# Moving two scans and a decay of B behind y in VectorE's order of a mixer block

## The chip, the cores and the metric

The kernel runs on one core of a Trainium2 chip. A core has five engines that run their own instruction streams and wait for one another by semaphores: TensorE (matrix products, PE in the profile; its weight loads are PEld), VectorE (DVE), ScalarE (ACT), GpSimd (POOL) and SyncE (SP), which here only issues transfers. The metric is the device time of one execution in microseconds (us).

## The reference

The input is 2 x 1024 tokens of 512 numbers. The reference computes three steps, each with a layernorm ahead of it and added to its input:

```
x = x + 0.5 * ffn(layernorm(x))      # 8 experts of 512x512, the two best per token
x = x + mixer(layernorm(x))
x = x + 0.5 * ffn(layernorm(x))
```

The mixer is a state space layer. With H = 32 heads of P = 64 channels, G = 8 groups, S = 32 states:

```
zxbcdt = (x @ W_in + b_in) * mup                  # z, x, B, C, dt
xBC = silu(conv(xBC) + conv_b)                    # 4 taps per channel, causal
dt  = softplus(dt + dt_bias);  a = exp(-dt * exp(A_log))
state[t] = a[t] * state[t-1] + dt[t] * x[t] * B[t]
y = state . C + D * x
y = y * silu(z);  y = y / rms(y over a group) * norm_w
out = y @ W_out + b_out
```

## The kernel before

Three blocks of code follow each other: the first ffn, the mixer, the second ffn. The change is in the mixer. It works through 8 groups of 256 channels, and in each group through 4 blocks of 512 tokens (`tb` is 0 to 3; `half` is the block's place in its sequence of 1024 tokens, since two blocks make one). A block is cut in four chunks of 128 tokens. Blocks are pipelined: while block `b` is finished, VectorE and ScalarE prepare block `nx = b.plus(1)`. Loops over groups run on every engine at once; each engine has its own fixed order per block, written by hand (`vector_block`, `scalar_block`, `tensor_block`, `pool_block`, `sync_block`), and semaphores that count up tie them together. There is no scheduler: the order in the code is the order on the engine.

What VectorE does in a block, by line:

- `scan_decay(nx, c)` (L1334), one for each chunk c: a scan along the tokens that turns the decay factors `a_rep` (loaded by SyncE, each row broadcast over 128 partitions) into all decays inside the chunk, in `wts`. Both inputs, `a_rep` and `ident4`, lie in SBUF.
- `decay_b(nx, half)` (L1346): B of two chunks, times the decay to the chunk's end, into `b_dec`; needs the scans of the two chunks.
- `weigh(nx, half)` (L1357): the decays of two chunks times the products of C and B; needs the same scans. TensorE's first products of the next block (L1061) wait for it.
- `chunk_state` (L1374, L1376): the state from chunk to chunk, when TensorE has made its products (L1074).
- `finish_y` (L1395, L1400): D*x is added to y from PSUM, then the product with silu(z). It waits for TensorE's products across chunks (L1091). In blocks with half 0 the state of the last chunk stands ahead of it.
- `convolve(nx, j)` (L1312), three instructions each: the taps of the next block's x.
- `split_y_lo` (L1308): the low part of y for the exact product.
- `mean_square` (L1363): the variance, from TensorE's sums (L1099). GpSimd makes the power -1/2 of it (`root`, L1456), which `add_out` needs.
- `add_out(b, i)` (L1386): output tile i times that root, added to `xres`. Tile 3 is added in the next block's turn.
- `split_w_lo` (L1294) and `split_wo_lo` (L1301): low parts of the next group's weights, in blocks 2, 3 and 0 of a group.

TensorE's block: products inside chunks (L1061), state products (L1074), one tile of the next block's input product (L1035), products across chunks (L1091), three more input tiles, sums of squares (L1099), the turning of x (L1047, when ScalarE's silu of the second half of the taps is made, L1233), and four output tiles (L1116). Output tiles 0 and 3 use the same bank of PSUM, so tile 3 waits for `add_out(b, 0)`. GpSimd's block: C of a block ahead times its decay (L1443), the addition of the squares (L1450), the power (L1456). SyncE loads for the block after next in a fixed order: rows 0 to 2 of `a`, each when the scan that still uses its place is done, then ten transfers of B, g, C and decays (L1502 to L1507), then row 3 of `a`; the new group's weights lie between them in some blocks.

Of the kernel before, what the change touches and what calls it, by code (L numbers as in the profile page):

```python
# [107 lines left out]
def build(nc, hidden, w_in, b_in, conv_w, conv_b, a_log, d_param, dt_bias, norm_w, w_out, b_out,  # L108
          mup, gate_w, expert_w, expert_b, out):
    ctx = ExitStack()  # L110
    with ctx:
# [855 lines left out]
        def next_weights(b):  # L967

            return At(b.g, b.k // NQ * NQ + NQ)
# [170 lines left out]
        def slot_of(i):  # L1140
            return w_raw[:, i % 2, :, :]
# [149 lines left out]
        def split_w_lo(dve, b, i):  # L1291
            dve.wait_ge(w_hi_made, b.in_group(IN_TILES, i + 1))
            dve.sem_inc(waited, 1)
            nc.vector.tensor_tensor(w_grp[LO][:, i, :, :], slot_of(i), w_grp[HI][:, i, :, :].bitcast(F32), ALU.subtract  # L1294
                                    ).then_inc(w_split, 1)
# [32 lines left out]
        def scan_decay(dve, b, c):  # L1328

            dve.wait_ge(a_in[c], b.count(16, 16))  # L1330
            if not b.first:
                dve.wait_ge(intra_done, b.count(QT, c + 1 - QT))
            dve.sem_inc(waited, 1)
            nc.vector.tensor_tensor_scan(wts[:, c, :], a_rep[:, c, :], ident4[:], 0.0, ALU.mult, ALU.add).then_inc(scan_done, 1)  # L1334

        def decay_b(dve, b, half):

            if half == 0:
                dve.wait_ge(blk_in[b.par], b.in_parity(BLK_LOADS * 16))
                if not b.first:  # L1340
                    dve.wait_ge(p_done, b.count(1))
            dve.wait_ge(scan_done, b.count(QT, 2 * half + 2))
            dve.sem_inc(waited, 1)
            both = slice(2 * half, 2 * half + 2)
            last = wts[:, both, :].rearrange("p c (h t) -> p c h t", h=GH)[:, :, :, P - 1:P]
            nc.vector.tensor_tensor(b_dec[:, both, :].rearrange("p c (h n) -> p c h n", h=GH),  # L1346
                                    b_tok[:, b.par, :].rearrange("p (c n) -> p c n", c=QT)[:, both, None, :].to_broadcast([P, 2, GH, NS]),
                                    last.to_broadcast([P, 2, GH, NS]), ALU.mult).then_inc(dec_ready, 1)
# [16 lines left out]
        def chunk_state(dve, b, c):  # L1365

            if c == 0:
                dve.wait_ge(p_done, b.count(1, 1))
            else:
                dve.wait_ge(state_ready, b.count(QT - 1, c))  # L1370
            dve.sem_inc(waited, 1)
            made = banks[4][:, c * P:c * P + 2 * HD]
            if b.half == 0 and c == 0:
                ins = nc.vector.tensor_copy(state[:, 1, :], made)  # L1374
            else:
                ins = nc.vector.scalar_tensor_tensor(state[:, (c + 1) % QT, :], state[:, c, :], e_ring[:, b.par, c * P + P - 1:c * P + P], made,  # L1376
                                                     ALU.mult, ALU.add)
            ins.then_inc(state_ready if c < QT - 1 else carried, 1)

        def add_out(dve, b, i):  # L1380

            dve.wait_ge(out_done, b.count(QT, i + 1))
            if i == 0:
                dve.wait_ge(rs_ready, b.count(1, 1))
            row = xres[:, b.tb * QT + i, :]
            nc.vector.scalar_tensor_tensor(row, out_banks_of[i][:], rs_grp[:, b.par, i:i + 1], row, ALU.mult, ALU.add).then_inc(out_added, 1)  # L1386
# [15 lines left out]
        def vector_block(dve, st, b):  # L1402
            nx = b.plus(1)
            if not b.first:
                add_out(dve, b.plus(-1), QT - 1)
            if not b.last:
                scan_decay(dve, nx, 0)
            for c in range(QT - 1):
                chunk_state(dve, b, c)
            if b.tb == 0:  # L1410
                split_wo_lo(dve, b)
            if weights_change(b, NQ - 1):
                split_w_lo(dve, next_weights(b), ZA)
                split_w_lo(dve, next_weights(b), ZB)
            if not b.last:
                scan_decay(dve, nx, 1)
                scan_decay(dve, nx, 2)
                decay_b(dve, nx, 0)
            finish_y(dve, b)
            if weights_change(b, NQ - 2):  # L1420
                split_w_lo(dve, next_weights(b), XA)
            if not b.last:
                convolve(dve, st, nx, 0)
                convolve(dve, st, nx, 1)
            split_y_lo(dve, b)
            if not b.last:
                scan_decay(dve, nx, 3)
                weigh(dve, nx, 0)
            mean_square(dve, b)
            if weights_change(b, NQ - 2):  # L1430
                split_w_lo(dve, next_weights(b), XB)
            add_out(dve, b, 0)
            if not b.last:
                decay_b(dve, nx, 1)
                weigh(dve, nx, 1)
            add_out(dve, b, 1)
            add_out(dve, b, 2)
# [484 lines left out]
```

## Time and profile before

| | |
|---|---|
| time, three runs | 1418.70, 1423.32, 1416.38 us, median 1418.7 |
| profiled execution | 1423.64 us, span of its instructions 1421.8 us |
| TensorE busy | 1180.3 us, 83% of the span |
| VectorE busy | 1039.2 us, 73% |
| ScalarE busy | 532.0 us, 37% |
| GpSimd busy | 331.0 us, 23% |
| 128 scans (L1334) | 152.3 us |
| 192 taps (L1312) of the mixer's x | 168.5 us |

The span is that of the instructions; the execution's own time is a little longer. The mixer's 32 blocks run from about 404 us to about 1178 us. TensorE's matrix products are pipelined, so one of 0.39 us starts 0.23 us after the last, and where a stage ends is best read from the start of the next. A row that joins several instructions gives the start of the first and the time until the last one's end.

### The profile page before, as it was taken

The page shows a single profiled execution, that of the slowest core. Times are in us where ns is not written, and L with a number is a line of the kernel's source. Part 1 is how long each engine was busy: PE and PEld are TensorE (multiplying, and loading weights), DVE is VectorE, ACT ScalarE, POOL GpSimd, SP SyncE. Part 2 cuts the span into 40 slices and gives each one's busy share as a digit, 9 for nine tenths or more (in the row PEclk, how much of TensorE's full clock was granted, in tenths as well). Part 3 has the DMA queues.
Part 4 walks back from the last instruction along what each step waited for, and adds up shares of the span by engine and source line. Part 5 has one row for each costly group of instructions (what it writes and reads, how often), then busy time and mean ns, then how long its engine had stood idle before and what let it go on. Part 6 is the DMA issues. An engine that isn't in the chain of part 4 may idle for free. (4 is left out here: it accounts for less than half of the span.)

```text
span 1421.8 us, 26048 instructions
## 1 busy us (share of the span) xinstructions
PE 1180.3 (83%) x7619; PEld 972.2 (68%) x7620; DVE 1039.2 (73%) x1632; ACT 532.0 (37%) x1200; POOL 331.0 (23%) x315
## 2 busy tenths in 40 slices
PE   5757993189579999999999899999999977589980
PEld 5646883167458777777777787777777767568870
DVE  6652334997778999899989889998898865533336
ACT  2401110156744545545444535454544431111110
POOL 1044661350011111111121111111111113046640
PEclk9999997599779999999999899999999985579995
DMA  9469446215572432543334325324434206934449
GB/s 358 178 265 402 166 162 219 93 45 178 150 212 78 119 89 70 120 110 70 111 88 101 87 70 129 86 72 114 107 76 114 62 1 266 384 112 164 164 136 354
DMA packets 111937, 209.17 MB, mean 147 GB/s; under 512 B 13710, under 2 KB 40954, under 8 KB 107542
## 3 DMA queue, kind: packets, MB, share of 16 engines
q1 hardware_dynamic: 96832, 150.86, 34.6%
q0 software_dynamic: 14784, 57.68, 11.4%
q8 instruction: 22, 0.36, 0.1%
q14 instruction: 21, 0.17, 0.0%
q10 hardware_dynamic: 278, 0.10, 0.0%
HBM read 145.67 MB, written 62.91 MB: 147 GB/s over the span
## 5 line engine op out<-in xcount | busy, mean ns | idle before, releaser
L1035 PE MATMUL bank<-xn_hi,w_hi 128*128 128x512 f32 x512 | 207.9, 406 | 12.8 <-DVE w_lo L1294 12.8
L1035 PE MATMUL bank<-xn_lo,w_hi 128*128 128x512 f32 x512 | 200.8, 392 | 0.0
L1035 PE MATMUL bank<-xn_hi,w_lo 128*128 128x512 f32 x512 | 200.8, 392 | 0.0
L1116 PE MATMUL bank<-wo_hi,y_both 128*128 128x512 f32 x512 | 178.0, 420 | 0.0
L692 DVE TENSOR_TENSOR mix_y_sb<-bank,mix_eb 128x512 f32<-128x512 f32 x78 | 53.9, 691 | 169.4 <-issue 97.6
L1312 DVE SCALAR_TENSOR_TENSOR x_c<-x_raw,par,x_c 128x512 f32<-128x512 f32 x192 | 168.5, 892 | 10.6
L1334 DVE TENSOR_TENSOR_SCAN wts<-a_flat,ident 128x512 f32<-128x512 f32 x128 | 152.3, 1211 | 4.7 <-DMA a_flat<-a_rows 4.7
L1450 POOL TENSOR_TENSOR z_c<-z_c 128x512 f32<-128x512 f32 x32 | 48.5, 1516 | 431.5 <-ACT z_c L1254 431.5
L533 ACT CAST mix_xg_T_hi<-bank 128x512 fp32r<-128x512 f32 x78 | 45.8, 587 | 259.9 <-PE bank L471 259.9
L480 PE MATMUL bank<-mix_w_hi,mix_xg_T_hi 128*128 x312 | 131.2, 421 | 11.4 <-issue 11.4
L1386 DVE SCALAR_TENSOR_TENSOR xres<-bank,rs_grp,xres 128x512 f32<-128x512 f32 x128 | 91.2, 745 | 48.7 <-PE bank L1116 25.6
L480 PE MATMUL bank<-mix_w_hi,mix_xg_T_lo 128*128 x312 | 124.2, 398 | 0.0
L480 PE MATMUL bank<-mix_w_lo,mix_xg_T_hi 128*128 x312 | 123.7, 396 | 0.0
L1035 PEld LDWEIGHTS bank<-xn_hi,w_hi 128*128 128x128 f32 x512 | 97.0, 189 | 38.1 <-DVE w_lo L1294 13.2
L1116 PEld LDWEIGHTS bank<-wo_hi,y_both 128*128 128x128 f32 x512 | 104.5, 204 | 22.6 <-DVE xres L1386 0.5
L558 POOL DMA_INDIRECT mix_xg<-xn_rows,mix_table x78 | 78.0, 1000 | 174.8 <-DVE mix_place L663 96.4
L1243 ACT ACTIVATE x_tok<-bank,dt_tok 128x64 f32<-128x64 f32 x512 | 108.6, 363 | 12.8 <-PE bank L1047 12.6
L1035 PEld LDWEIGHTS bank<-xn_hi,w_lo 128*128 128x128 f32 x512 | 96.8, 189 | 20.7
L1035 PEld LDWEIGHTS bank<-xn_lo,w_hi 128*128 128x128 f32 x512 | 97.1, 190 | 18.5
L1116 PE MATMUL bank<-wo_lo,y_both 128*128 128x512 f32 x256 | 105.5, 412 | 0.0
L552 POOL DMA_INDIRECT pair_rows<-mix_y_sb,mix_place x78 | 77.3, 991 | 60.2 <-DVE mix_y_sb L692 51.6
L1357 DVE TENSOR_TENSOR wts<-wts,g_in 128x1024 f32<-128x1024 f32 x64 | 77.5, 1211 | 4.8
(239 smaller groups left out, 2162.4 us busy)
## 6 DMA issues: line engine op xcount, KB each, us to landing
a_flat<-a_rows SPq DMA_DIRECT2D x128, 256.0 KB, 3.7
mix_w_raw<-pair_rows SPq DMA_DIRECT2D x16, 1024.0 KB, 12.9
w_raw<-in_L_attn_W_in_dram SPq DMA_DIRECT2D x36, 256.0 KB, 3.7
mix_w_raw<-in_L_ffn_expert_w_dram SPq DMA_DIRECT2D x8, 1024.0 KB, 11.6
xn_rows<-mix_xn SPq DMA_DIRECT2D x8, 1024.0 KB, 13.9
w_parts_hi<-mix_w_hi SPq DMA_DIRECT2D x8, 1024.0 KB, 19.4
w_parts_lo<-mix_w_lo SPq DMA_DIRECT2D x8, 1024.0 KB, 22.0
g_rows<-g_stage SPq DMA_DIRECT2D x16, 512.0 KB, 3.2
```

Source lines behind the costliest of these rows:

```text
L480: last = nc.tensor.matmul(out_banks[u][:], m.xg_T[px][:, u, k, :], m.w[pw][:, ds(e * KD + k * D, D)], start=(k == 0 and n == 0), stop=(k = ...
L552: nc.gpsimd.indirect_dma_start(pair_rows[:, :], bass.IndirectOffsetOnAxis(m.place[:, n:n + 1], 0), m.y_sb[:, n % U, :], None).then_inc(m.y ...
L558: nc.gpsimd.indirect_dma_start(m.xg[:, n % U, :], None, xn_rows[:, :], bass.IndirectOffsetOnAxis(m.table[:, n:n + 1], 0)).then_inc(m.xg_in ...
L692: nc.vector.tensor_tensor(m.y_sb[:, u, :], out_banks[u][:], m.eb[:, ds(e, D)], ALU.add).then_inc(m.y_ready, 1)
L1035: last = nc.tensor.matmul(banks[i % 2][:], w_grp[pw][:, i, k, :], xn[px][:, k, b.tb * BLK:(b.tb + 1) * BLK], start=(k == 0 and n == 0), st ...
L1116: last = nc.tensor.matmul(out_banks_of[i][:], y_part[py][:, j, i * P:(i + 1) * P], wo[pw][:, j, :], start=(j == 0 and n == 0), stop=(j == ...
L1243: last = nc.scalar.activation(x_tok[:, c, h * HD:(h + 1) * HD], half_banks[c // 2][:, first:first + HD], ACT.Copy, scale=dt_tok[:, ds(b.gr ...
L1312: ins = nc.vector.scalar_tensor_tensor(dst, src[:, k:k + BLK], w[k], dst, ALU.mult, ALU.add)
L1334: nc.vector.tensor_tensor_scan(wts[:, c, :], a_rep[:, c, :], ident4[:], 0.0, ALU.mult, ALU.add).then_inc(scan_done, 1)
L1357: nc.vector.tensor_tensor(w, w, g, ALU.mult).then_inc(wts_ready, 1)
L1386: nc.vector.scalar_tensor_tensor(row, out_banks_of[i][:], rs_grp[:, b.par, i:i + 1], row, ALU.mult, ALU.add).then_inc(out_added, 1)
L1450: nc.gpsimd.tensor_tensor(z_c[:, b.par, 0, :], z_c[:, b.par, 0, :], z_c[:, b.par, 1, :], ALU.add).then_inc(sq_added, 1)
```

## The change

Of the four scans of the next block, scans 1 and 2 and the first half of `decay_b` stood ahead of `finish_y`, and scan 3 behind the split of y. Now only scan 1 is ahead of `finish_y`; the first half of `decay_b` and scan 2 follow the split of y, and scan 3 follows the mean square (and the split of a weight tile in block 2). Nothing else moves on any engine, and no wait or semaphore count changes.

```diff
             if not b.last:
                 scan_decay(dve, nx, 1)
-                scan_decay(dve, nx, 2)
-                decay_b(dve, nx, 0)
             finish_y(dve, b)
...
             split_y_lo(dve, b)
             if not b.last:
-                scan_decay(dve, nx, 3)
+                decay_b(dve, nx, 0)
+                scan_decay(dve, nx, 2)
                 weigh(dve, nx, 0)
             mean_square(dve, b)
             if weights_change(b, NQ - 2):
                 split_w_lo(dve, next_weights(b), XB)
+            if not b.last:
+                scan_decay(dve, nx, 3)
             add_out(dve, b, 0)
```

VectorE's row in the first block of the mixer, before the change (scans are `wts<-a_flat,ident`, the decays of B `b_dec<-b_tok,wts`, y is `x_c<-x_c,par,bank`, then its product with z):

```order
239 L1301 SCALAR_TENSOR_TENSOR wo_lo<-w_raw,par,wo_hi 128x512 x2
240 L1334 SCALAR_TENSOR_TENSOR wts<-a_flat,ident 128x512 x2
241 L1346 TENSOR_TENSOR b_dec<-b_tok,wts 128x256
242 L1376 SCALAR_TENSOR_TENSOR state<-state,e_ring,bank 128x128
243 L1395 SCALAR_TENSOR_TENSOR x_c<-x_c,par,bank 128x512 x2
244 L1400 TENSOR_TENSOR x_c<-x_c,z_c 128x1024
```

The same place now:

```order
239 L1301 SCALAR_TENSOR_TENSOR wo_lo<-w_raw,par,wo_hi 128x512 x2
240 L1334 SCALAR_TENSOR_TENSOR wts<-a_flat,ident 128x512
241 L1376 SCALAR_TENSOR_TENSOR state<-state,e_ring,bank 128x128
242 L1395 SCALAR_TENSOR_TENSOR x_c<-x_c,par,bank 128x512 x2
243 L1400 TENSOR_TENSOR x_c<-x_c,z_c 128x1024
```

One scan and the decays of B are gone from the stretch ahead of y. Further on in the same block, before the change, from the split of y (`y_both`) to the later `add_out`s (`xres`); `v_grp` is the mean square:

```order
246 L1308 TENSOR_TENSOR y_both<-x_c,y_both 128x1024
247 L1334 SCALAR_TENSOR_TENSOR wts<-a_flat,ident 128x512
248 L1357 TENSOR_TENSOR wts<-wts,g_in 128x1024
249 L1363 TENSOR_SCALAR v_grp<-bank 128x4
250 L1386 SCALAR_TENSOR_TENSOR xres<-bank,rs_grp,xres 128x512
251 L1346 TENSOR_TENSOR b_dec<-b_tok,wts 128x256
252 L1357 TENSOR_TENSOR wts<-wts,g_in 128x1024
```

And now:

```order
245 L1308 TENSOR_TENSOR y_both<-x_c,y_both 128x1024
246 L1346 TENSOR_TENSOR b_dec<-b_tok,wts 128x256
247 L1334 SCALAR_TENSOR_TENSOR wts<-a_flat,ident 128x512
248 L1357 TENSOR_TENSOR wts<-wts,g_in 128x1024
249 L1363 TENSOR_SCALAR v_grp<-bank 128x4
250 L1334 SCALAR_TENSOR_TENSOR wts<-a_flat,ident 128x512
251 L1386 SCALAR_TENSOR_TENSOR xres<-bank,rs_grp,xres 128x512
252 L1346 TENSOR_TENSOR b_dec<-b_tok,wts 128x256
253 L1357 TENSOR_TENSOR wts<-wts,g_in 128x1024
```

The decays and one scan stand behind the split of y, and another scan has come between the mean square and the first `add_out`.

## Rows read from the trace of the kernel before

**Rows 1.** TensorE, VectorE and the clock over six whole groups (stretch, its us, then busy us)

```profile
507.08:1086.40 579.32, 552.22 (x3985) 448.89 (x3984) 519.13 (x675) 285.50 (x708) 92.52 (x72) 0.97 0.37 95
```

**Rows 2.** VectorE in order of time (start us, us, line, out<-in, count [idle before <-releaser])

```profile
586.55 1.40 DVE L1395 SCALAR_TENSOR_TENSOR x_c<-x_c,par,bank 128x512 f32<-128x512 f32 x2
...
610.90 1.40 DVE L1395 SCALAR_TENSOR_TENSOR x_c<-x_c,par,bank 128x512 f32<-128x512 f32 x2
...
703.25 2.33 DVE L1334 TENSOR_TENSOR_SCAN wts<-a_flat,ident 128x512 f32<-128x512 f32 x2
...
705.50 0.40 DVE L1346 TENSOR_TENSOR b_dec<-b_tok,wts 128x256 f32<-128x256 f32 x1
...
706.08 1.40 DVE L1395 SCALAR_TENSOR_TENSOR x_c<-x_c,par,bank 128x512 f32<-128x512 f32 x2
...
718.88 0.75 DVE L1386 SCALAR_TENSOR_TENSOR xres<-bank,rs_grp,xres 128x512 f32<-128x512 f32 x1 [1.32 <-POOL rs_grp L1456]
...
719.55 0.76 DVE L1346 TENSOR_TENSOR b_dec<-b_tok,wts 128x256 f32<-128x256 f32 x1
...
729.61 1.40 DVE L1395 SCALAR_TENSOR_TENSOR x_c<-x_c,par,bank 128x512 f32<-128x512 f32 x2 [0.25 <-PE bank L1091]
...
752.67 1.40 DVE L1395 SCALAR_TENSOR_TENSOR x_c<-x_c,par,bank 128x512 f32<-128x512 f32 x2
...
766.37 0.75 DVE L1386 SCALAR_TENSOR_TENSOR xres<-bank,rs_grp,xres 128x512 f32<-128x512 f32 x1 [1.00 <-POOL rs_grp L1456]
...
777.89 1.39 DVE L1395 SCALAR_TENSOR_TENSOR x_c<-x_c,par,bank 128x512 f32<-128x512 f32 x2
```

**Rows 3.** TensorE in order of time, starts of stages in groups 0 to 7

```profile
427.89 1.97 PE L1047 MATMUL bank<-ident,x_c 128*128 128x128 f32 x8 [0.22 <-ACT x_c L1233]
...
702.82 0.94 PE L1091 MATMUL bank<-c_ring,state 64*128 64x128 f32 x12
...
714.91 1.97 PE L1047 MATMUL bank<-ident,x_c 128*128 128x128 f32 x8 [1.03 <-ACT x_c L1233]
...
722.72 1.97 PE L1061 MATMUL bank<-wts,x_tok 128*64 128x128 f32 x32
...
728.15 1.16 PE L1091 MATMUL bank<-c_ring,state 64*128 64x128 f32 x16
...
738.88 1.09 PE L1047 MATMUL bank<-ident,x_c 128*128 128x128 f32 x8 [0.25 <-ACT x_c L1233]
...
745.39 1.97 PE L1061 MATMUL bank<-wts,x_tok 128*64 128x128 f32 x32
...
762.12 1.09 PE L1047 MATMUL bank<-ident,x_c 128*128 128x128 f32 x8 [1.03 <-ACT x_c L1233]
...
768.77 1.97 PE L1061 MATMUL bank<-wts,x_tok 128*64 128x128 f32 x32
...
1103.39 1.97 PE L1047 MATMUL bank<-ident,x_c 128*128 128x128 f32 x8 [1.03 <-ACT x_c L1233]
```

**Rows 4.** GpSimd and VectorE in order of time, three places where they meet

```profile
717.74 1.02 POOL L1456 TENSOR_TENSOR rs_grp<-v_grp,minus_half 128x4 f32<-128x4 f32 x1 [4.97 <-DVE v_grp L1363]
...
764.70 0.68 DVE L1294 TENSOR_TENSOR w_lo<-w_raw,w_hi 128x512 fp32r<-128x512 f32 x1
...
764.96 1.29 POOL L1456 TENSOR_TENSOR rs_grp<-v_grp,minus_half 128x4 f32<-128x4 f32 x1 [4.97 <-DVE v_grp L1363]
...
772.96 1.29 POOL L1443 TENSOR_TENSOR c_ring<-c_ring,e_ring 128x512 f32<-128x512 f32 x1 [6.71 <-DMA e_ring<-e_rows]
...
773.07 1.72 DVE L1294 TENSOR_TENSOR w_lo<-w_raw,w_hi 128x512 fp32r<-128x512 f32 x1
```

**Rows 5.** The same view as rows 1, of one stretch from L1047 to L1061

```profile
714.90:722.70 7.80, 7.79 (x32) 6.44 (x32) 6.33 (x9) 4.02 (x17) 2.28 (x2) 0.82 0.37 101
```

**Rows 6.** SyncE's queue in order of time: issues of loads

```profile
701.02 5.14 SPq L1492 DMA_DIRECT2D a_flat<-a_rows  x3
...
766.32 0.33 SPq L1502 DMA_DIRECT2D b_tok<-b_rows  x1
```

## The prediction

> **What bounds the kernel now.** I read the busy table first, then the mixer cut at the first product of a block (L1061), then one group in order of time on VectorE, TensorE and GpSimd. The mixer runs 32 blocks, eight groups (one per group of channels) of four (one per time block, which I call block 0 to 3 of a group). Six whole groups take 579.32 us, 96.55 each [rows 1]. In them TensorE is busy 552.22 and VectorE 519.13 us, so neither is idle long, and what counts is the loop between them. It runs: y is finished on VectorE (the pair at L1395; call its start F), then the product with z, the six taps, silu on ScalarE, the turning of x on TensorE (L1047), the four output tiles (L1116), the next block's L1061, one input tile, the products across chunks (L1091), and y again.
>
> The rows give the pieces. F to L1047 is 8.83 us (706.08 to 714.91) in block 0, 9.27 (729.61 to 738.88) in block 1, 9.45 (752.67 to 762.12) in block 2 [rows 2, 3]. In all three TensorE waited there for silu (1.03, 0.25, 1.03), so an earlier F brings L1047 forward. L1047 to the next L1061 is 6.51 (738.88 to 745.39), 6.65 in block 2 (762.12 to 768.77). L1061 to L1091 is 5.43 (722.72 to 728.15), and from L1091 to F 1.46 where VectorE waits for it (729.61, idle 0.25); in blocks 0 and 2 it is 0.94 + 0.30 + 0.26, the last for the chunk state that stands ahead of y, together 1.50. So TensorE's loop, F to F, is 8.83 + 6.51 + 5.43 + 1.46 = 22.23 for block 0 to 1; 9.27 + 6.51 + 5.43 + 1.50 = 22.71 for 1 to 2; 9.45 + 6.65 + 5.43 + 1.46 = 22.99 for 2 to 3; for 3 to 0 I take block 1's 22.71. VectorE's own loop is as long: 23.53 (706.08 to 729.61) less 0.25 of waiting on TensorE is 23.28; 23.06 (to 752.67); 25.22 (to 777.89), of which 1.04 is a split held up by GpSimd (1.72 against 0.68) [rows 2, 4]; and 24.35 (586.55 to 610.90) for 3 to 0, with wo's split in it.
>
> TensorE's clock adds to this. The stretch from L1047 to L1061 took 7.80 us at a mean granted clock of 0.82, so partly at 1.2 for 2.4 GHz [rows 5], and 6.51 elsewhere. Twelve of the 31 such stretches were long, the first at 427.89, the last at 1103.39 [rows 3], by 1.3 to 2.6 us (I take 1.6): 19 us in all, 2.4 a group. Each began behind an idle time of 1.03 or more at L1047 or at the sum of squares (L1099) ahead of it; none began behind 0.25. Five were behind block 0, five behind block 2, two behind block 3.
>
> **The change, part by part.** Nothing is added or taken away; VectorE's work per block is the same.
>
> *In front of y* one scan and the decays of B's first half go: 1.12 + 0.32 = 1.44 us (the scans from 703.25, two in 2.33 with 0.08 of overlap; L1346 at 705.50, and F at 706.08 with 0.26 for the chunk state between) [rows 2]. What that buys is bounded by TensorE: y's products ended 703.76 in block 0, so VectorE came (706.08 - 0.26 - 703.76 - 0.30) = 1.76 late and all 1.44 count; in block 1 it waited, 0 counts; in block 2 (L1061 at 745.39, + 5.43 + 1.50 = 752.32) it was 0.35 late; in block 3 (768.77 + 5.43 + 1.46 = 775.66 for 777.89) 2.2, so all 1.44 [rows 2, 3]. Gain by this term alone 3.2 a group, 26 us. The question is how much comes back.
>
> *Behind the split of y* the decays and scan 2 take the place of scan 3, so the mean square comes 0.32 later after F.
>
> *Between the mean square and add_out(0)* VectorE idled 1.32, from 717.56 to 718.88, while GpSimd's power, started 717.74, ran 1.02 us [rows 2, 4]. Scan 3 (1.13) now stands there. Either it lies in that idle time and costs nothing, or it holds GpSimd up. The power starts 0.18 behind the mean square's end, and by then scan 3 is running, since VectorE begins an instruction 0.08 before the last one's end. The rows show how VectorE's instructions with both inputs in SBUF stand beside GpSimd's: the split at 764.70 (0.68) made the power take 1.29 for 1.02, to 766.25, which puts its true start at 765.23, 0.15 before the split's end; the other way round, C's scaling from 772.96 (1.29) made the split at 773.07 take 1.72 for 0.68 [rows 4], and B's decays take 0.76 for 0.40 (719.55, 705.50) [rows 2]. A scan has two SBUF inputs too (a_rep, ident4), but none of the 128 scans met a GpSimd instruction in this trace. Bounds: 0 if a scan lets GpSimd by; if not, scan 3 (1.21 long) holds the port from 717.48 to 0.15 before its end, 718.54, and the power starts there for 717.74: 0.80. I take 0.80, by the nearest rows.
>
> The Trainium skill (SBUF — State Buffer, Who interferes with whom) has a rule against this change: a VectorE instruction with two SBUF inputs and a GpSimd instruction that reads SBUF share a port as an exclusive lock, and whichever starts first keeps it for its whole length. By that rule it is 0.80; rows 4 agree for splits, and no row shows it of a scan.
>
> *What add_out(0) releases.* Output tile 3 uses the bank of tile 0. In block 2 add_out(0) ended at 766.37 + 0.75 = 767.12, 5.00 behind L1047, and the stretch's 6.65 for 6.51 says that tile 3 waited 0.14 for it. In block 0 it ended (719.63) 4.72 behind L1047, so there 4.86 - 4.72 = 0.14 is slack. Add_out(0) is now 0.32 + 0.80 = 1.12 later after F; TensorE's loop grows by 0.98. In block 2 the split of w goes first, then the power, then scan 3 behind the power (issued 765.31, port free 766.25): add_out(0) at 767.2 for 766.37, 0.85 + 0.32 = 1.17 later, with no slack.
>
> *The tail.* In VectorE's loop 1.44 goes in front and 1.12 comes behind: -0.32 a block. Queued behind the waiting add_out(0) are decays and weights of the second half (TensorE wants them some 2 us later, so free), two more add_outs and scan 0.
>
> *Queues passed.* SP's load of a's row 2 waits for scan 2, and the ten loads of the block after next stand behind it; now they start after the taps. Block loads took 6.64 us from the first issue (766.32) until GpSimd could scale C (772.96) [rows 4, 6]; the load of row 2 was issued by 706.16, 0.58 behind its scan's end, and I allow 0.4 for the next issue [rows 6]. So C is scaled (1.29) 1.13 + 0.58 + 0.4 + 6.64 = 8.8 us after scan 2's start, a block ahead of its use: no wait. But scan 0 starts there as well: scan 2 and weights 2.3, mean square to add_out(0) 2.2, four add_outs at 0.67, decays and weights 1.7 give 8.9. If GpSimd is first, scan 0 loses 1.05, less the 0.36 that L1346 loses to it now [rows 2]: +0.7 on VectorE's loop in blocks 0, 1 and 3. It is a coin's toss; I take half.
>
> **Sum.** Larger loop of the two, without collision: 0 to 1 max(22.23 + 0.98, 23.28 - 0.32) = 23.2; 1 to 2 max(22.71 + 0.98, 23.06 - 0.32) = 23.7; 2 to 3 max(22.99 + 1.17, 25.22 - 1.04 - 0.32) = 24.2; 3 to 0 max(23.7, 24.35 - 0.32) = 24.0: 95.1 a group. With it the first becomes 23.7 and the last 24.7: 96.3. Half and half: 95.7. Slow clock: the waits at L1047 behind blocks 2 and 3 shrink from 1.03 to about 0.7, so I let their seven long stretches go and keep five, 1.0 a group. 96.7 against 96.55 now: 0.15 a group, 1.2 over eight. From the profiled execution's 1423.64 (span 1421.8) that is 1424.8; that execution lies 4.9 above the median 1418.7, so the forecast is **1420**, no change. Its own range: no collision -3, collision everywhere +6, clock from none slow (-8) to as now (+11), not all at once: 1406 to 1434.
>
> **Rivals.**
> *A, the scan lets GpSimd by.* Then add_out(0) is only 0.32 later (0.39 in block 2), the idle 1.32 is filled, and the loops are 22.4, 22.9, 23.4 and 24.35 - 1.44 + 0.32 = 23.2: 91.9, with 0.5 of slow clock 92.4; 4.15 less times 8 is -33, so 1385. For it: no row shows a scan in the way. Against: every two-input instruction seen was.
> *B, the new wait slows the clock.* A wait of 1 us ahead of tile 3 in each of 32 blocks is as long as those that stood ahead of the slow stretches. If each is followed by 1.3 us lost (7.80 for 6.51), that is 41.6 for 19 now, less up to 3 if no collision: +20, so 1439. It decides from the point where more than some 17 of 31 blocks have a slow stretch. Against: tile 3's wait lies between full 512-column products, where now it lies by L1099's and L1047's short ones, and no row has such a wait.
> *C, no part of it matters:* VectorE waits for y in every block already at the new order and tile 3 has more slack than I read; 1419, told from the forecast by the wait ahead of tile 3.
>
> **Chances.** Forecast 0.60, A 0.17, B 0.15, C 0.08. A measurement tells 0.5%, 7 us. Faster: A, and 0.3 of the forecast, 0.35. Slower: B, and 0.15 of the forecast, 0.24. Same 0.41. The range leaves out the larger part of A and half of B: 1391 to 1436.
>
> **What would show it.** Right: F waits for L1091 in blocks 0 and 1; the power (L1456) takes about 2 us instead of 1.02, or starts 1.1 after the mean square; add_out(0) still idles about 1 us behind scan 3; TensorE waits on xres (L1386) ahead of tile 3; the wait at L1047 falls below 1.03 in blocks 2 and 3. Wrong: the power still takes 1.02 beside a running scan (A), granted clock in the six groups below the 0.97 of now (B), scan 0 at 2.3 us in most blocks (the toss lost).

## The result: 0.4% faster, and where it came from

The kernel after takes 1413.18 us (median of 11 runs, 1411.22 to 1415.89), the kernel before 1419.77 (11 runs, 1416.38 to 1425.71): a ratio of 0.9956, with an interval of 0.9941 to 0.9971. The forecast was 1420, and the range held the time. The change is worth 6.6 us, some 0.8 in each of the eight groups, where I had said no change.

The profiled execution of after took 1413.18 us, its span is 1411.5. First its six whole groups, in the columns of [rows 1] (stretch, its length, then busy us of TensorE, its weight loads, VectorE, ScalarE and GpSimd, granted clock, DMA share, GB/s):

```profile
504.46:1076.88 572.42, 542.12 (x3985) 435.75 (x3984) 520.08 (x674) 283.14 (x708) 116.75 (x72) 1.00 0.36 96
```

572.42 us, 95.40 a group for 96.55. The granted clock rose from 0.97 to 1.00, and TensorE's busy time fell by 10 us for the same 3985 records, since fewer products ran at the lower clock. VectorE's busy time is the same; GpSimd's rose by 24.23 us. What lies behind both changes is what the rest of this document is about.

VectorE in one group of after, the rows that answer to [rows 2] (start, us, line, out<-in, count, idle before and its releaser):

```profile
701.36 1.40 DVE L1395 SCALAR_TENSOR_TENSOR x_c<-x_c,par,bank 128x512 f32<-128x512 f32 x2
710.46 0.41 DVE L1346 TENSOR_TENSOR b_dec<-b_tok,wts 128x256 f32<-128x256 f32 x1
713.05 0.15 DVE L1363 TENSOR_SCALAR v_grp<-bank 128x4 f32<-128x4 f32 x1
713.12 1.21 DVE L1334 TENSOR_TENSOR_SCAN wts<-a_flat,ident 128x512 f32<-128x512 f32 x1
715.26 0.75 DVE L1386 SCALAR_TENSOR_TENSOR xres<-bank,rs_grp,xres 128x512 f32<-128x512 f32 x1 [0.93 <-POOL rs_grp L1457]
715.93 0.42 DVE L1346 TENSOR_TENSOR b_dec<-b_tok,wts 128x256 f32<-128x256 f32 x1
...
719.61 2.23 DVE L1334 TENSOR_TENSOR_SCAN wts<-a_flat,ident 128x512 f32<-128x512 f32 x1
...
724.55 1.41 DVE L1395 SCALAR_TENSOR_TENSOR x_c<-x_c,par,bank 128x512 f32<-128x512 f32 x2 [0.35 <-PE bank L1091]
...
748.25 1.40 DVE L1395 SCALAR_TENSOR_TENSOR x_c<-x_c,par,bank 128x512 f32<-128x512 f32 x2
...
772.59 1.41 DVE L1395 SCALAR_TENSOR_TENSOR x_c<-x_c,par,bank 128x512 f32<-128x512 f32 x2
...
796.27 1.40 DVE L1395 SCALAR_TENSOR_TENSOR x_c<-x_c,par,bank 128x512 f32<-128x512 f32 x2
```

GpSimd in the same group (L1457 is the power, L1444 C's scaling; each is one line further down than before):

```profile
713.38 1.76 POOL L1457 TENSOR_TENSOR rs_grp<-v_grp,minus_half 128x4 f32<-128x4 f32 x1 [4.52 <-DVE v_grp L1363]
719.48 1.28 POOL L1444 TENSOR_TENSOR c_ring<-c_ring,e_ring 128x512 f32<-128x512 f32 x1 [4.33 <-DMA e_ring<-e_rows]
...
760.94 2.37 POOL L1457 TENSOR_TENSOR rs_grp<-v_grp,minus_half 128x4 f32<-128x4 f32 x1 [5.31 <-DVE v_grp L1363]
769.02 1.30 POOL L1444 TENSOR_TENSOR c_ring<-c_ring,e_ring 128x512 f32<-128x512 f32 x1 [5.72 <-DMA e_ring<-e_rows]
...
791.51 2.01 POOL L1444 TENSOR_TENSOR c_ring<-c_ring,e_ring 128x512 f32<-128x512 f32 x1 [4.76 <-DMA e_ring<-e_rows]
```

TensorE in the same group:

```profile
710.21 1.09 PE L1047 MATMUL bank<-ident,x_c 128*128 128x128 f32 x8 [0.24 <-ACT x_c L1233]
...
716.07 0.50 PE L1116 MATMUL bank<-wo_hi,y_both 128*128 128x512 f32 x1 [0.65 <-DVE xres L1386]
...
717.67 1.97 PE L1061 MATMUL bank<-wts,x_tok 128*64 128x128 f32 x32
...
757.77 1.09 PE L1047 MATMUL bank<-ident,x_c 128*128 128x128 f32 x8 [0.96 <-ACT x_c L1233]
...
764.23 0.50 PE L1116 MATMUL bank<-wo_hi,y_both 128*128 128x512 f32 x1 [1.26 <-DVE xres L1386]
765.82 1.97 PE L1061 MATMUL bank<-wts,x_tok 128*64 128x128 f32 x32
```

And one line of the table of waits of after:

```profile
PE bank L1116 <- DVE xres L1386: 22.7, 29, 1.3
```

What to see. The power takes 1.76 where it took 1.02, because scan 3 runs beside it, and VectorE still idles 0.93 behind scan 3. From y's start to add_out(0) it is 13.90 (701.36 to 715.26) where it was 12.80 (706.08 to 718.88, [rows 2]). TensorE pays for it ahead of tile 3, a wait that before did not have: L1047 to L1061 is 7.46 (710.21 to 717.67), 6.51 before. That is the price. The gain is in the first and the last lines: y to y is 23.19, 23.70, 24.34 and 23.68, together 94.91. And TensorE waits at L1047 for only 0.24 where it waited 1.03.

Read from the first L1061 of one group to that of the next, four of the six groups take 94.91 to 94.96, the other two 96.75 and 95.96. Only the 96.75 has a stretch of slow clock in it, worth 0.69. What both have is C's scaling ahead of scan 0 at the end of block 3, so that scan 0 takes 2.29 and 2.27, and y to y there is 24.77 and 24.69 for 23.70. The group of 95.96, at full clock throughout, and its scaling and scan 0:

```profile
980.92:1076.88 95.96, 90.23 (x665) 72.39 (x664) 87.22 (x114) 47.27 (x118) 19.47 (x12) 1.00 0.34 95
...
982.78 1.29 POOL L1444 TENSOR_TENSOR c_ring<-c_ring,e_ring 128x512 f32<-128x512 f32 x1 [4.37 <-DMA e_ring<-e_rows]
982.88 2.27 DVE L1334 TENSOR_TENSOR_SCAN wts<-a_flat,ident 128x512 f32<-128x512 f32 x1
```

### The profile page after: what moved, and what is told of

Its sections match the earlier page's. It is cut to its first block and busy times, and to the rows that moved or that the text cites. A ratio compares the mean times of both kernels' runs of the same rounds, so it can differ in the third digit from the quotient of the medians.

```text
span 1411.5 us, 26048 instructions
## 1 busy us (share of the span) xinstructions
PE 1164.7 (83%) x7619; PEld 953.5 (68%) x7620; DVE 1044.4 (74%) x1632; ACT 529.2 (37%) x1200; POOL 361.2 (26%) x315
## 5 line engine op out<-in xcount | busy, mean ns | idle before, releaser
L1334 DVE TENSOR_TENSOR_SCAN wts<-a_flat,ident 128x512 f32<-128x512 f32 x128 | 167.0, 1306 | 3.6 <-DMA a_flat<-a_rows 3.6
L1116 PEld LDWEIGHTS bank<-wo_hi,y_both 128*128 128x128 f32 x512 | 98.3, 192 | 54.6 <-DVE xres L1386 35.0
L1035 PEld LDWEIGHTS bank<-xn_hi,w_hi 128*128 128x128 f32 x512 | 96.7, 189 | 38.1 <-DVE w_lo L1294 13.3
L1451 POOL TENSOR_TENSOR z_c<-z_c 128x512 f32<-128x512 f32 x32 | 44.0, 1374 | 295.5 <-ACT z_c L1254 295.5
L1444 POOL TENSOR_TENSOR c_ring<-c_ring,e_ring 128x512 f32<-128x512 f32 x32 | 50.4, 1576 | 242.4 <-DMA e_ring<-e_rows 242.4
L1116 PE MATMUL bank<-wo_lo,y_both 128*128 128x512 f32 x256 | 101.5, 397 | 0.0
L1457 POOL TENSOR_TENSOR rs_grp<-v_grp,minus_half 128x4 f32<-128x4 f32 x32 | 60.0, 1874 | 152.1 <-DVE v_grp L1363 152.1
## 6 DMA issues: line engine op xcount, KB each, us to landing
mix_w_raw<-in_L_ffn_expert_w_dram SPq DMA_DIRECT2D x8, 1024.0 KB, 11.7
```

What stands on the lines that cost most here:

```text
L1035: last = nc.tensor.matmul(banks[i % 2][:], w_grp[pw][:, i, k, :], xn[px][:, k, b.tb * BLK:(b.tb + 1) * BLK], start=(k == 0 and n == 0), st ...
L1116: last = nc.tensor.matmul(out_banks_of[i][:], y_part[py][:, j, i * P:(i + 1) * P], wo[pw][:, j, :], start=(j == 0 and n == 0), stop=(j == ...
L1444: nc.gpsimd.tensor_tensor(c_ring[:, b.par, :], c_ring[:, b.par, :], e_ring[:, b.par, :], ALU.mult).then_inc(cdec_made, 1)
L1457: nc.gpsimd.tensor_tensor(rs_grp[:, b.par, :], v_grp[:], minus_half[:, 0:QT], ALU.pow).then_inc(rs_ready, 1)
```

## Experiments

I read a block's length as the time from one start of L1061 to the next, and call the time from L1047 to the next L1061 a stretch, a slow one where it is longer because part of it ran at the lower clock. The ratios are against the kernel before, run on the same chip between them. My theory after the result had three parts: a running scan keeps GpSimd's power waiting; what y gains in front, tile 3 loses behind; and what is left of the gain is TensorE's clock, which slows behind fewer blocks. The rival for the last part was that the two-input split of w, which GpSimd's C scaling held up in the kernel before, is what went away.

**TensorE's waits filled, nothing moved.** The kernel before, with four more products of 512 columns ahead of L1047 where TensorE waits for silu:

```
+        def fill(pe, b, n):
+            pe.wait_ge(tok_ready, b.count(QT))
+            for i in range(n):
+                nc.tensor.matmul(banks[2][:], xn[HI][:, i % KD, 0:P], xn[HI][:, i % KD, 0:BLK], start=True, stop=True)
...
+                if b.tb != 1:
+                    fill(pe, nx, 4)
                 turn_x(pe, nx)
```

> The kernel before, with four extra products of 512 columns (0.9 us) on TensorE ahead of the turning of x (L1047) in blocks 0, 2 and 3 of a group, where it waits 1.03 to 1.15 for silu; their result is overwritten. Clock theory (the change gained because TensorE's slow stretches went from 12 to 2, and its new order costs some 1.4 us a group at full clock): the slow stretches nearly go here as well, by 8 x 2 us and more, so 1400 to 1407, ratio about 0.988, faster than the changed kernel. Rival, y comes earlier and that is the gain, the clock is a bystander: the same as before or a little slower, ratio 0.998 to 1.003, slow stretches or not.

Measured: 1414.72 us, ratio 0.9976 (0.9961 to 0.9991). The six groups:

```profile
504.35:1076.78 572.43, 558.19 (x4058) 447.23 (x4057) 521.58 (x673) 286.23 (x708) 93.51 (x72) 1.00 0.37 96
```

Of twelve slow stretches two are left: the first (7.10 for 7.93) and one behind block 3 (7.79, from 974.24). The clock theory had 0.988 for this, and it missed: 0.9976 is just beside the 0.998 of its rival. Four of the six groups take 95.2 to 95.35, no less than the 95.14 that a group of the kernel before takes with one slow stretch: block 3 now takes 25.0 where it was 23.42. VectorE's row (its lines are 7 further down in this kernel, so L1301 is the split of w) and GpSimd's:

```profile
769.44 2.35 DVE L1301 TENSOR_TENSOR w_lo<-w_raw,w_hi 128x512 fp32r<-128x512 f32 x2
...
769.36 1.29 POOL L1450 TENSOR_TENSOR c_ring<-c_ring,e_ring 128x512 f32<-128x512 f32 x1 [6.75 <-DMA e_ring<-e_rows]
```

In before VectorE waits 0.70 for TensorE's state products (L1074, at 676.71) behind the slow stretch of block 2, which puts it off far enough for C's scaling to be over when the splits come; without it they collide, as they did where [rows 4] were taken. So a group of before has either the slow stretch (block 2 of 24.85 for 23.38) or a block 3 longer by 1.6 with the collision in it, and taking away one brings the other. By this run a full-clock group of before, with the collision, is 95.3 long; one of after is 94.9, or 95.96 where scan 0 is held up.

**Scan 3 alone moved.** The kernel before, with only the last edit of the change:

```
             split_y_lo(dve, b)
             if not b.last:
-                scan_decay(dve, nx, 3)
                 weigh(dve, nx, 0)
             mean_square(dve, b)
...
+            if not b.last:
+                scan_decay(dve, nx, 3)
             add_out(dve, b, 0)
```

> The kernel before with scan 3 alone moved between the mean square and add_out(0); scan 2 and the first decays stay in front of y. Port theory (a running scan keeps GpSimd's power waiting): the power takes 1.76 instead of 1.02; but the mean square comes 1.13 earlier after F, so add_out(0) begins about 0.3 earlier after F than before, and a group costs about 2 us less: ratio 0.988 to 0.992, better than the whole change. Rival, the front of y is what pays: nothing or slower, ratio 0.998 or more, since y is as late as before.

Measured: 1407.10 us, ratio 0.9924 (0.9902 to 0.9946). The power takes 1.76 to 1.78 in 24 blocks, but the mean square comes one scan earlier, so that add_out(0) is 12.45 behind y (612.44 to 624.89) for 12.80, and L1047 to L1061 stays 6.50. A group with no slow stretch takes 92.9 to 93.0, and the mean of the six is 94.04 for 95.40 in after: one part of the change does more than the whole.

**The front of y alone.** The kernel after, with scan 3 back ahead of the mean square:

```
                 scan_decay(dve, nx, 2)
                 weigh(dve, nx, 0)
+                scan_decay(dve, nx, 3)
             mean_square(dve, b)
...
-            if not b.last:
-                scan_decay(dve, nx, 3)
             add_out(dve, b, 0)
```

> The changed kernel with scan 3 ahead of the mean square: the front of y alone. Theory: add_out(0) is then 0.32 + 1.13 later after F than before, later than the change has it by 0.3, the power takes 1.02 again, tile 3 waits about 1.2 to 1.3 in each block: ratio 1.000 to 1.006 to before (slow clock decides within that). Rival, an earlier y pays by itself: ratio 0.995 or less.

Measured: 1429.17 us, ratio 1.0073 (1.0052 to 1.0093). The rows of one block, VectorE, GpSimd, TensorE:

```profile
707.39 1.40 DVE L1395 SCALAR_TENSOR_TENSOR x_c<-x_c,par,bank 128x512 f32<-128x512 f32 x2
...
721.78 0.75 DVE L1386 SCALAR_TENSOR_TENSOR xres<-bank,rs_grp,xres 128x512 f32<-128x512 f32 x1 [1.31 <-POOL rs_grp L1456]
...
720.64 1.02 POOL L1456 TENSOR_TENSOR rs_grp<-v_grp,minus_half 128x4 f32<-128x4 f32 x1 [6.43 <-DVE v_grp L1363]
...
722.58 0.50 PE L1116 MATMUL bank<-wo_hi,y_both 128*128 128x512 f32 x1 [1.01 <-DVE xres L1386]
```

The ratio is a little above the 1.006 that I had as the most. The power is 1.02 again, but add_out(0) is 14.39 behind y (14.28 in four of the six blocks 0), and tile 3 waits 1.01. L1047 to L1061 is 7.82, a group 97.0 to 98.0. What was taken from ahead of y came back behind it, and cost more than it gave. From block 0 to 1 and from 1 to 2 VectorE waits for TensorE's L1091 (1.34 ahead of y at 828.72, 0.63 ahead of the chunk state at 852.51), so there TensorE's loop bounds the block, which runs from y over add_out(0) to tile 3. From block 2 to 3 and from 3 to 0 it waits for little but GpSimd's power (1.00 and 1.31), so there its own loop does.

**The scan without the second SBUF input.** The kernel after, with scan 3's second input read from PSUM:

```
-                scan_decay(dve, nx, 3)
+                scan_decay(dve, nx, 3, True)
...
-            nc.vector.tensor_tensor_scan(wts[:, c, :], a_rep[:, c, :], ident4[:], 0.0, ALU.mult, ALU.add).then_inc(scan_done, 1)
+            nc.vector.tensor_tensor_scan(wts[:, c, :], a_rep[:, c, :], banks[4][:] if psum else ident4[:], 0.0, ALU.mult, ALU.add).then_inc(scan_done, 1)
```

> The changed kernel with the second input of scan 3 read from PSUM (bank 4) instead of ident4 in SBUF, which makes the decays of chunk 3 wrong: the same length and place, but one SBUF input. Port theory: the power takes 1.02 again and starts 0.33 behind the mean square, add_out(0) comes 0.8 earlier, tile 3 waits 0.2 for 0.94: three us a group less, 1385 to 1392, ratio 0.977 to 0.982. Rival, the power is held by something else (its semaphore, VectorE being busy at all): 1.76 stays, and the ratio is that of the change, 0.9956.

Measured: 1393.78 us, ratio 0.9824 (0.9804 to 0.9844), just above the range that I had. VectorE and GpSimd:

```profile
709.65 0.15 DVE L1363 TENSOR_SCALAR v_grp<-bank 128x4 f32<-128x4 f32 x1
709.72 1.21 DVE L1334 TENSOR_TENSOR_SCAN wts<-a_flat,bank 128x512 f32<-128x512 f32 x1
711.12 0.75 DVE L1386 SCALAR_TENSOR_TENSOR xres<-bank,rs_grp,xres 128x512 f32<-128x512 f32 x1 [0.19 <-POOL rs_grp L1457]
...
709.98 1.02 POOL L1457 TENSOR_TENSOR rs_grp<-v_grp,minus_half 128x4 f32<-128x4 f32 x1 [4.53 <-DVE v_grp L1363]
```

The same scan, as long (1.21), at the same place, and the power beside it takes 1.02 (1.04 in the first block), but for the seven blocks in which a split of w stands beside it (1.29 or 1.30). L1047 to L1061 is 6.70 for 7.45, and a group is 92.54 to 92.57 with no slow stretch. Between this kernel and after stands only where the scan's second input lies, so the second input in SBUF is what costs the power its 0.74, and it is worth some 19 us (0.9956 against 0.9824). The Trainium skill (SBUF — State Buffer, Who interferes with whom) has it so: with at most one SBUF input, outside its two-port modes, a VectorE instruction does not contend with GpSimd; with two it contends with a GpSimd instruction that reads SBUF, over a shared port that is an exclusive lock. The trace agrees for scans now: 1.76 against 1.02.

**Fill, and C's scaling out of the way.** The first experiment, with GpSimd's C scaling put behind its power:

```
-            if not b.last:
-                decay_c(pool, b.plus(1))
             add_squares(pool, b)
             root(pool, b)
+            if not b.last:
+                decay_c(pool, b.plus(1))
```

> The kernel before with the four filling products, and with GpSimd's scaling of C moved behind its power in the same block, so that it no longer waits for a load and no longer meets the weights' splits in block 3. In the run with the filling products alone the slow stretches were gone, but block 3 took 25.0 us for 23.4, because GpSimd's scaling held the first split (1.7 for 0.68) in every group. Theory (slow clock and that collision stand in for each other, 1.6 us a group each, and the filling bought little because it traded one for the other): both gone, 23.4 to 23.8 in block 3, 1.2 to 1.6 us a group under the filling products alone: 1401 to 1407, ratio 0.987 to 0.991. Rival (the time of a group is set by VectorE's work and does not care): 0.996 to 0.999, as with the filling products alone.

Measured: 1412.01 us, ratio 0.9947 (0.9927 to 0.9967). The splits take 1.29 for two, no collision, and block 3 takes 24.34 for 25.0. The rest of block 3's excess stayed, so a full-clock group is 94.6 and not the 93.5 that the sum of the four shortest blocks of before had let me expect. Three slow stretches came back as well (8.13 behind block 0, from 709.84, 8.11 and 8.08 behind block 3). The expectation missed: the collision explains 0.7 of a group, not 1.6. The other 0.9 of block 3 is no loss that could be taken away: in a full-clock group of this run (651 to 701 us) VectorE waits for nothing but the power (0.99 in block 2, 1.31 in block 3), so its own loop, 24.52 and 24.60 from y to y in blocks 2 and 3, is the length. The 23.42 of before was short because its L1061 had started late, behind the slow stretch.

**Decays into the idle time, the rest as before.** Scan 2 stays ahead of y; both decays of B stand behind the mean square, both weighings behind add_out(0):

```
                 scan_decay(dve, nx, 2)
-                decay_b(dve, nx, 0)
             finish_y(dve, b)
...
                 scan_decay(dve, nx, 3)
-                weigh(dve, nx, 0)
             mean_square(dve, b)
...
+            if not b.last:
+                decay_b(dve, nx, 0)
+                decay_b(dve, nx, 1)
             add_out(dve, b, 0)
             if not b.last:
-                decay_b(dve, nx, 1)
+                weigh(dve, nx, 0)
                 weigh(dve, nx, 1)
```

> The kernel before with its scans as they were, but both decays of B (0.4 us each) behind the mean square and both weighings behind add_out(0). Port theory: an instruction of 0.4 us instead of a scan of 1.2 behind the mean square lets GpSimd's power start some 0.2 later at most, the weighing (1.12) no longer stands ahead of the mean square, so add_out(0) comes about 1 us earlier after F and tile 3 does not wait; F comes 0.3 earlier. Loops of TensorE alone: some 92 us a group at full clock, ratio 0.976 to 0.985. Rival (what gains is only the earlier y): 0.997, the 0.3 us of the decays in the blocks where y waits for VectorE.

Measured: 1403.05 us, ratio 0.9854 (0.9815 to 0.9894), with runs from 1389.80 to 1407.54. A group without a slow stretch takes 92.21, the mean of the profiled execution is 93.87, and its slow stretches are behind blocks 0 and 3. The spread goes with the clock: the two shortest runs, 1389.80 and 1393.02, had a mean granted clock of 0.923 and 0.924, the other four, 1402.93 to 1407.54, had 0.911 to 0.917. That is 10 to 18 us within one kernel.

**The same with the front of the change.** Here the two come together: one scan ahead of y as in after, scans 2 and 3 ahead of the mean square, decays behind it, weighings behind add_out(0). Against the kernel after:

```
             split_y_lo(dve, b)
             if not b.last:
-                decay_b(dve, nx, 0)
                 scan_decay(dve, nx, 2)
-                weigh(dve, nx, 0)
+                scan_decay(dve, nx, 3)
             mean_square(dve, b)
...
             if not b.last:
-                scan_decay(dve, nx, 3)
+                decay_b(dve, nx, 0)
+                decay_b(dve, nx, 1)
             add_out(dve, b, 0)
             if not b.last:
-                decay_b(dve, nx, 1)
+                weigh(dve, nx, 0)
                 weigh(dve, nx, 1)
```

> The changed kernel's front of y (scan 2 behind it too), scans 2 and 3 ahead of the mean square, both decays behind it and both weighings behind add_out(0). Port theory: as the run above but with one more scan ahead of the mean square: some 93 to 94 us a group, ratio 0.985 to 0.993; the earlier y is worth less than what the scan costs add_out(0). Rival (the earlier y pays by itself): better than the run above.

Measured: 1388.29 us (1387.37 to 1391.74), ratio 0.9785 (0.9763 to 0.9806), well ahead of both kernels. Its six groups:

```profile
501.80:1054.29 552.49, 533.77 (x3985) 436.17 (x3984) 511.10 (x673) 282.49 (x708) 104.93 (x72) 1.00 0.35 100
```

VectorE and GpSimd in one block:

```profile
693.53 1.40 DVE L1395 SCALAR_TENSOR_TENSOR x_c<-x_c,par,bank 128x512 f32<-128x512 f32 x2
...
702.85 2.33 DVE L1334 TENSOR_TENSOR_SCAN wts<-a_flat,ident 128x512 f32<-128x512 f32 x2
705.10 0.13 DVE L1363 TENSOR_SCALAR v_grp<-bank 128x4 f32<-128x4 f32 x1
705.15 0.74 DVE L1346 TENSOR_TENSOR b_dec<-b_tok,wts 128x256 f32<-128x256 f32 x2
706.56 0.75 DVE L1386 SCALAR_TENSOR_TENSOR xres<-bank,rs_grp,xres 128x512 f32<-128x512 f32 x1 [0.66 <-PE bank L1116]
...
705.41 1.03 POOL L1457 TENSOR_TENSOR rs_grp<-v_grp,minus_half 128x4 f32<-128x4 f32 x1 [4.95 <-DVE v_grp L1363]
```

The two decays (0.74 together) lie in the idle time and the power beside them takes 1.03. Add_out(0) is 13.03 behind y, 0.87 less than in after, L1047 to L1061 is 6.51, and there is no slow stretch in the six groups: 92.08 a group. My expectation missed: I had 93 to 94 a group and a time behind the run above, and the rival's "better than the run above" is what came. At full clock the two are level, 92.08 and 92.21, although add_out(0) is 13.03 behind y here and 11.7 there; L1047 to L1061 is 6.5 in both, so the earlier add_out(0) bought tile 3 nothing more. So most of the 15 us between the medians goes with the clock: this kernel's five runs, at 0.923 to 0.925, took 1387.37 to 1391.74, and the two runs of the kernel above at such a clock took 1389.80 and 1393.02.

**A longer two-input instruction in the idle time.** The decays let the power by and the scan did not. Is it the scan, or its length? The kernel before, with the first weighing (1.20 us, an ordinary two-input instruction like the decays) in scan 3's place:

```
                 scan_decay(dve, nx, 3)
-                weigh(dve, nx, 0)
             mean_square(dve, b)
...
+            if not b.last:
+                weigh(dve, nx, 0)
             add_out(dve, b, 0)
```

> The kernel before with one step moved: the first weighing of B (1.20 us, a plain two-input VectorE instruction, both inputs in SBUF) goes from ahead of the mean square to between the mean square and the first add_out, where scan 3 stands in the kernel after. If every VectorE instruction with two inputs in SBUF holds GpSimd's power as scan 3 did (1.76 for 1.02), this run is like the one with scan 3 alone moved there: power 1.7 to 1.8, add_out(0) within 0.2 us of where it is now after y's start, ratio 0.990 to 0.994. If only the scan does it (in two other runs the two decays of B, 0.40 each and of the same form as the weighing, stood beside the power and it took 1.03), the power takes 1.02, add_out(0) comes 0.2 to 0.5 us behind the weighing's end or earlier than now, and the ratio is 0.983 to 0.989.

Measured: 1406.46 us, ratio 0.9932 (0.9912 to 0.9953).

```profile
642.48 0.13 DVE L1363 TENSOR_SCALAR v_grp<-bank 128x4 f32<-128x4 f32 x1
642.53 1.21 DVE L1357 TENSOR_TENSOR wts<-wts,g_in 128x1024 f32<-128x1024 f32 x1
644.74 0.75 DVE L1386 SCALAR_TENSOR_TENSOR xres<-bank,rs_grp,xres 128x512 f32<-128x512 f32 x1 [1.00 <-POOL rs_grp L1457]
...
642.78 1.83 POOL L1457 TENSOR_TENSOR rs_grp<-v_grp,minus_half 128x4 f32<-128x4 f32 x1 [3.05 <-DVE v_grp L1363]
```

The weighing holds the power as the scan does, 1.83 in 24 blocks: it is not the scan's form. Add_out(0) is 12.50 behind y in most blocks 0, 0.3 earlier than in before, where I had within 0.2. The power ends 1.02 behind the moment 0.15 before the weighing's end (643.74 - 0.15 + 1.02 = 644.61), the figure the prediction took from a split. With the decays, the first one's end less 0.15 (705.15 + 0.40 - 0.15) is 705.40, and the power started at 705.41: it had nothing to wait for. The power had then started ahead of the second decay, and yet the two decays took 0.74, so the power did not hold the second one up, as C's scaling holds up B's decays (0.76 for 0.40, [rows 2]). Here the trace does not bear out a lock for the length of the first instruction, and why stays open.

**The kernel before, a second profile.** To see how much the slow stretches scatter between executions:

> The kernel before once more, for a second profile. If the slow stretches of TensorE's clock are a matter of the order of work, they are the same twelve, in the same blocks; if they vary from run to run, the count differs, and the profiled execution's 4.9 us over the median is explained by it. The span lies between 1414 and 1424.

Measured: 1422.94 us, mean of six groups 96.12 (576.71 us, clock 0.97) for 96.55. It has 13 slow stretches for 12: six behind block 2 (of seven), five behind block 0, two behind block 3. In the six groups there are nine in either profile. Against this execution after gains 0.72 a group, 5.8 us over eight; against the first 1.15, 9.2 us. The runs' medians differ by 6.6.

## Why the prediction was wrong, step by step

I had 96.7 a group where 95.40 was measured. Two terms are wrong: the slow clock, 1.0 taken and 0.1 measured, which is most of it, and the sum at full clock, 95.7 taken and 95.3 measured.

*y starts earlier, and VectorE waits for TensorE from block 0 to 1 and from 1 to 2.* Right: in the group shown y waits for L1091 in block 1 (0.35), and in block 2 the chunk state ahead of it does (0.28). The sum also had TensorE's loop the larger from block 2 to 3, and there VectorE waits for no product.

*Scan 3 holds the port, power 0.80 late.* Right: add_out(0) is 2.21 behind the mean square (713.05 to 715.26) for 1.47 (717.41 to 718.88), so 0.74. The mean square of before:

```profile
717.41 0.15 DVE L1363 TENSOR_SCALAR v_grp<-bank 128x4 f32<-128x4 f32 x1
```

In block 2, behind the split, the power took 2.37. The PSUM run shows the cause, and rival A (the scan lets GpSimd by, 1385) is refuted: with a scan that does let it by, the time was 1393.78.

*Tile 3 waits, TensorE's loop 0.98 longer (1.17 in block 2).* Right: 7.46 for 6.51, 0.95; in block 2, 8.05 for 6.65, 1.40, which is 0.23 more than said.

*C's scaling against scan 0, a coin's toss.* Right that they meet and that either may lose: scan 0 took 2.23 at 719.61, and GpSimd was the one to wait at 791.51 (2.01). What it costs was half wrong. In block 0 I took 0.5 where scan 0 loses, and it cost nothing: y to y is 23.18 and 23.19 with it and 23.16 to 23.20 without, since VectorE waits for y's products either way (0.35 or 1.37). From block 3 to 0 it cost 1.0, in two of the six.

*The sum of 95.7 a group at full clock.* Measured 95.3, of which 0.36 is scan 0 held up at block 3 in two groups of six. By blocks: 23.45 taken (half and half) and 23.2 measured; 23.7 and 23.70; 24.2 and 24.34; 24.35 and a mean of 24.04. The third agrees by luck. I had it from TensorE's loop, but VectorE waits for no product there, so it is VectorE's own loop, which I had at 23.86 (25.22 - 1.04 - 0.32). The last is VectorE's loop from block 3 to 0, mis-sized by 0.3: from before's 24.35 I took only 0.32. But the decays of the second half cost 0.76 there because C's scaling ran beside them; in after the scaling comes later and they take 0.42 (715.93). With that 24.35 - 0.32 - 0.34 = 23.69, as measured in four groups, and with scan 0 held up 24.7, as in the other two. I had set those 0.36 against the collision with scan 0 alone, not in the case without it.

*The slow clock, 1.0 a group.* This is the step that failed in its mechanism. I kept the five slow stretches behind block 0, on the ground that only the waits behind blocks 2 and 3 would shrink. Yet my own first term brought y forward by 1.44 in block 0, and the wait for silu at L1047 hangs on y: it fell there from 1.03 to 0.24 (710.21), in block 3 from 1.14 to 0.22 or 0.24, in block 2 from 1.03 to 0.96. After has two slow stretches in 31, behind the first block and in the stretch of the row below, whose wait at L1047 was 1.03 again, since scan 0 had been held up ahead of it (the view of [rows 5]; the clock of 0.79 says that part of it ran at 1.2 for 2.4 GHz). Its 8.13 for 7.44 is all that the slow clock cost the six groups, 0.12 a group:

```profile
901.10:909.30 8.20, 8.19 (x34) 6.62 (x36) 7.12 (x11) 4.01 (x17) 1.76 (x1) 0.79 0.50 127
```

With both terms mended the forecast is 95.3 + 0.1 = 95.4 a group for the 96.7 that I took, and the gain is there.

Where the gain comes from, then. The kernel before with its waits filled takes 572.43 us over the six groups and after takes 572.42, each at a clock of 1.00 and with one slow stretch. So at one clock the two orders are level in these profiles. With nine slow stretches instead of one, before takes 96.55 or 96.12 a group, so by the profiles the whole gain of 0.72 to 1.15 a group is the clock's. By the medians it is the larger part: filling the waits alone gained 4.9 us, the change 6.6. The comparison is not an exact one, since each order at full clock has a collision of its own: the fill run has the split of w held up in all six groups (before in two), after has scan 0 held up in two. At their best after is ahead, 94.9 for 95.2, a balance of y 1.44 earlier and add_out(0) 1.10 later after it, and the scan's collision gives that back. The rival that the split's collision alone went away is refuted by the runs with fill: its whole removal was worth 0.7 a group in all six, and before has it in two.

*Rival B (the new wait slows the clock)* is refuted: tile 3's waits, 0.65 and up to 1.26, are there in 29 blocks, and the stretch with the longest of them had a granted clock of 1.00:

```profile
757.77:765.82 8.05, 6.79 (x32) 5.17 (x32) 6.97 (x11) 5.55 (x20) 2.37 (x1) 1.00 0.43 126
```

*Rival C (nothing matters)* is refuted by the wait ahead of tile 3, 0.65 at 716.07, and by the one at L1047, 0.24 for 1.03.

Open: what puts a stretch into the slow clock. Over eight profiles (both of before, after, and the five experiments that neither fill the waits nor put scan 3 ahead of the mean square in after), leaving out the first block, none of 131 waits at L1047 of 0.98 us or less had a slow stretch behind it, and 43 of 101 waits of 1.01 or more had. That is a count and no bound: in the two runs with fill, three stretches behind waits of 0.99 and 1.00 were slow too, and one behind no wait at L1047 at all (709.84, where TensorE had waited 0.68 ahead of the sum of squares); and why 58 of the long waits had none, no run tells.

## What to carry to other kernels

When two steps move, follow each one to the release that the other engine waits for: y 1.44 earlier was worth little because add_out(0), which frees tile 3's bank, came 1.10 later after it, and one half of the change (0.9924) beat the whole. Work put into VectorE's idle time while GpSimd computes what VectorE waits for costs nothing here if it has one input outside SBUF, or if it is short: two decays of 0.40 fit, a scan or a weighing of 1.2 holds GpSimd up by 0.75 or 0.8. Even so it can pay, as it did where one such instruction moved alone (0.9924, 0.9932). And when an idle time that precedes slow stretches hangs on an event you move, move the slow stretches in the sum as well.

## What the runs showed of the hardware

- A scan with both inputs in SBUF holds GpSimd's power (1.76 for 1.02), with one input in PSUM it does not; a weighing holds it as well (1.83); two decays of 0.40 do not (1.03).
- Scan 0 (1.21) took 2.23 when C's scaling had started first, and GpSimd's scaling 2.01 for 1.28 when the scan had. It cost 1.0 a block where VectorE's loop was the longer, and nothing where VectorE waited for TensorE.
- One kernel, with decays in the idle time, took 1389.80 and 1393.02 at a mean clock of 0.923 and 0.924, and 1402.93 to 1407.54 at 0.911 to 0.917.
- Slow clock and port collision can stand in for each other: four extra products, which brought the clock from 0.97 to 1.00, gained 0.24%, since the 1.5 us of a slow stretch came back in block 3 as a collision of 1.03 (0.7 of it on the group's length) and as VectorE's own loop.
